# A four-layer graph network: the edge network run one pair of tiles deeper in flight

**Profiler page.** One profiled execution on the slowest core, in us unless ns is written; L12 is line 12 of the kernel. 1 busy time (PEld: TensorE's weight loads), 2 busy tenths in 40 slices (PEclk: granted clock), 3 DMA queues, 4 the chain that ended last, 5 costly groups with the idle time before them and its releaser, 6 DMA issues.

```text
span 3097.9 us, 40944 instructions
## 1 busy us (share of the span) xinstructions
PE 2466.3 (80%) x14103; PEld 1740.8 (56%) x14103; DVE 1194.5 (39%) x3901; ACT 651.0 (21%) x1457; POOL 1304.2 (42%) x1361
## 2 busy tenths in 40 slices
PE   2367777677775999779999988889998378887887
PEld 1144444444443778545555545549998266676666
DVE  7534444344441222235454444441001833333333
ACT  0411111111110111134454434341111200000000
POOL 0554455444445000065555545530000366666664
PEclk7678888888887999989999999999999567887888
DMA  3621111111111323343444433433211133333332
GB/s 97 243 61 51 61 54 56 56 50 62 52 52 39 109 99 105 99 107 103 109 107 104 109 94 98 106 88 112 73 65 34 58 94 100 98 99 99 99 99 73
DMA packets 191712, 269.29 MB, mean 87 GB/s; under 512 B 115891, under 2 KB 138172, under 8 KB 191244
## 3 DMA queue, kind: packets, MB, share of 16 engines
q0 software_dynamic: 58656, 140.66, 16.0%
q1 hardware_dynamic: 132844, 125.92, 13.0%
HBM read 203.52 MB, written 62.93 MB: 86 GB/s over the span
## 4 chain that ended last, share of the span: by engine, by line
PE 50%; another core or an unknown queue 19%; DVE 13%; issue 10%; ACT 7%; DMA 1%; SPq 1%; DVEq 1%; ACTq 0%
PE bank L2758 7%; PE bank L2618 6%; PE bank L2472 5%; PE bank L2470 5%; PE bank L2471 5%; PE bank L2768 3%; ACT arena L2317 3%; DVE arena L2865 3%; PE bank L2603 2%; DVE arena L2864 2%; PE bank L2589 2%; PE bank L2461 2%; PE bank L2737 1%; PE bank L2698 1%
## 5 line engine op out<-in xcount | busy, mean ns | idle before, releaser
L2195 POOL DMA_INDIRECT arena<-table_qd,arena x442 | 424.5, 960 | 642.6 <-DMA arena<-payload 527.1
L2184 POOL DMA_INDIRECT payload<-arena x416 | 408.6, 982 | 442.9 <-DVE arena L2890 313.0
L2472 PE MATMUL bank<-arena 128*128 128x256 bf16 x1875 | 515.1, 275 | 21.2 <-issue 21.1
L2470 PE MATMUL bank<-arena 128*128 128x256 bf16 (+1 forms) x1875 | 510.6, 272 | 23.1 <-issue 21.1
L2471 PE MATMUL bank<-arena 128*128 128x256 bf16 x1875 | 512.6, 273 | 18.4 <-issue 17.9
L2208 POOL DMA_INDIRECT arena<-table_h,arena x416 | 400.6, 963 | 255.8 <-issue 106.3
L2758 PE MATMUL bank<-arena 128*128 128x128 f32 x1664 | 296.6, 338 | 100.8 <-DVE arena L3187 63.1
L2758 PEld LDWEIGHTS bank<-arena 128*128 128x128 f32 x1664 | 262.9, 242 | 164.8 <-DVE arena L3187 84.7
L2461 PE MATMUL bank<-arena 128*128 128x400 bf16 x600 | 192.2, 434 | 186.9 <-ACT arena L2239 142.7
L2618 PE MATMUL bank<-arena 128*64 128x257 f32 (+1 forms) x884 | 244.8, 399 | 84.3 <-ACT arena L2317 44.4
L3034 DVE TENSOR_TENSOR arena<-bank,arena 128x512 f32<-128x512 f32 x221 | 152.3, 689 | 259.0 <-PE bank L2603 101.9
(11 more groups left out here) (239 smaller groups left out, 3263.5 us busy)
## 6 DMA issues: line engine op xcount, KB each, us to landing
arena<-table_a SPq DMA_DIRECT2D x50, 800.0 KB, 4.3
table_a<-arena SPq DMA_DIRECT2D x25, 800.0 KB, 3.7
payload<-arena SPq DMA_DIRECT2D x26, 561.0 KB, 7.5
arena<-payload SPq DMA_DIRECT2D x221, 66.0 KB
arena<-in_payload POOLq DMA_DIRECT2D x52, 264.0 KB, 3.1
arena<-table_qd,arena POOLq DMA_INDIRECT x442
payload<-arena POOLq DMA_INDIRECT x416
arena<-table_h,arena POOLq DMA_INDIRECT x416
```

The costliest lines, as they stand in the source:

```text
L2184: pool.indirect_dma_start(payload, bass.IndirectOffsetOnAxis(ap=place[:, t:t + 1], axis=0), pay[g % 4][:, k * PAYW:(k + 1) * PAYW], None). ...
L2195: pool.indirect_dma_start(entry(s, 196, 452), None, table_qd, bass.IndirectOffsetOnAxis(ap=entry(s, 1, 2, I32), axis=0)).then_inc(s_g[s], 16)
L2470: pe.matmul(to[:, 0:w], counts[:, s, :], h[:, 0:w], start=(s == 0), stop=False)
L2472: mm = pe.matmul(to[:, 0:D], counts[:, s, :], h[:, 514:770], start=False, stop=(s == NT - 1))
```

**Timings so far.**

- time, median of 3 (lowest to highest): 3121.77 us (3113.2 to 3123.1)
- profiled execution: time, span: 3100.05 us, 3097.9 us
- TensorE matmul busy, whole span: 2466.3 us (80%)
- edge stage, 1320 to 2075 us: TensorE busy: 672.66 of 755.00 us, granted clock 0.98
- VectorE, ScalarE, GpSimd busy in that window: 352.35, 330.06, 416.23 us

**Task.**

```python
def _L1_gnn_ref(h, edge_indices, edge_attr, W1, b1, W2, b2, W_ih, b_ih, W_hh, b_hh):
    row, col = (edge_indices[0], edge_indices[1])
    edge_in = jnp.concatenate([h[row], h[col], edge_attr], axis=-1)
    msg = jax.nn.relu(edge_in @ W1.T + b1) @ W2.T + b2
    agg = jax.ops.segment_sum(msg, row, num_segments=h.shape[0])
    gx = agg @ W_ih.T + b_ih
    gh = h @ W_hh.T + b_hh
    xr, xz, xn = jnp.split(gx, 3, axis=-1)
    hr, hz, hn = jnp.split(gh, 3, axis=-1)
    r = jax.nn.sigmoid(xr + hr)
    z = jax.nn.sigmoid(xz + hz)
    n = jnp.tanh(xn + r * hn)
    h_new = (1.0 - z) * n + z * h
    return h_new
...
h = jnp.maximum(_layernorm(x, axis=-1), 0.0)
x = x + _L1_gnn_ref(h, edge_index, edge_attr_64, ...)
```

**Patch.**

`turn`, `match` and `turn_back` run three pairs ahead of the sums in place of two; `pre` and `add_receivers` run two ahead (before: one, and none by VectorE's count), `relu` one ahead. The stages of the gated unit stay behind turn q of each engine's list. Buffers, banks, the ring and all instructions stay as they are.

```diff
@@ direct_scalar
             turn_back(0)
             turn_back(1)
+            turn_back(2)
+            relu(0)
             for q in range(PAIRS2):
-                if q + 2 < PAIRS2:
-                    turn_back(q + 2)
-                relu(q)
+                if q + 3 < PAIRS2:
+                    turn_back(q + 3)
+                if q + 1 < PAIRS2:
+                    relu(q + 1)
                 if q >= BPAIRS:
                     gru_act(q // BPAIRS - 1, q % BPAIRS)
@@ direct_tensor
             turn(0)
             turn(1)
             pre(0)
+            turn(2)
+            pre(1)
             for q in range(PAIRS2):
+                if q + 3 < PAIRS2:
+                    turn(q + 3)
                 if q + 2 < PAIRS2:
-                    turn(q + 2)
-                if q + 1 < PAIRS2:
-                    pre(q + 1)
+                    pre(q + 2)
                 add_up(q)
                 if q >= BPAIRS:
                     gru_pe(q // BPAIRS - 1, q % BPAIRS)
@@ direct_vector
             match(0)
             match(1)
+            match(2)
+            add_receivers(0)
+            add_receivers(1)
             for q in range(PAIRS2):
+                if q + 3 < PAIRS2:
+                    match(q + 3)
                 if q + 2 < PAIRS2:
-                    match(q + 2)
-                add_receivers(q)
+                    add_receivers(q + 2)
                 if q >= BPAIRS:
                     gru_dve(q // BPAIRS - 1, q % BPAIRS)
```

**Effect.** The kernel now needs 5.0% more time.

The changed kernel takes 3274.71 us (median of 10 runs, 3258.45 to 3280.15) against 3118.62 us before: ratio 1.0503, 95% interval 1.0475 to 1.0531, so 157 us slower. The forecast was 54 us faster.

The account below looks back on a forecast made before the run. The prediction took the edge network to be bounded by TensorE's turns plus the waits before its edge sums, not by the gathers. It summed 42 + 12 = 54 us of gain to 3068 us, range 3022 to 3106.

Parts of the forecast that it names:

- The wait of the sums for the ReLU: Edge network: TensorE sat idle 82.7 us before its edge sums, mostly on ScalarE's ReLU; the change removes the ReLU wait.
- An ordinary turn shrinks by 0.29 us: Edge sums start 0.12 + 0.17 us earlier in six of a bucket's nine pairs: 42 us over 24 buckets.
- the other 57 us of idle time: Recorded idle time outside ordinary turns (start, gated-unit stages, table loads); a quarter was to come back, summed as 12 us.
- Nothing is added or taken away: Edge network: the ReLU of pair q moves a whole turn ahead of its sum, into 2.05 us of other TensorE work.
- The later gated unit: VectorE adds receivers before the gates' arithmetic, about 3 us later; ScalarE's sigmoid delays transposes' copy: 1 to 2 us per bucket.
- The strongest way to the other side: Delayed sigmoid, tanh, square root hold ScalarE; TensorE loses over 3 us in each of 24 buckets: about 3140 us; slower 0.07.

Follow-up runs that it names:

- both edits: The changed kernel with match one pair earlier (q+4) and the gated unit's stage in front of add_receivers q+2: 3108.76 us, ratio 0.9844 to the kernel before.

**Why the prediction was wrong.**

The main cause of the loss: in VectorE's list the change moved `add_receivers` (the addition of the receivers' rows to the products) two pairs forward and `match` (the one-hot of senders) only one. The one-hot of pair q+4, without which TensorE may not begin its next turn, then stood behind the receivers of pair q+2, which wait for the products of the turn under way, and behind the gated unit's stage. TensorE's idle time before the transposes went from 0.0 to 183.0 us, 168.7 us of it ended by `match`. VectorE's work, which had run beside TensorE, came into series with it. Two runs pin this down from both sides. With `match` alone put one pair further ahead, the changed kernel went from 5.0% slower than before to 0.94% faster. With `match` alone put one pair later, the kernel before became 5.06% slower, as much as the changed kernel's own loss (5.03%), without any deeper flight.

Point by point:

- *The wait of the sums for the ReLU bounds the stage, and one more pair in flight removes it.* Right. Idle time before the sums went from 82.7 us to nothing.
- *An ordinary turn shrinks by 0.29 us.* Right in kind, and a little small where nothing else was in the way: with `match` earlier and the unit's stage first, turns of 1.95 us were seen, against 2.35 before, so 0.40 less. In the changed kernel itself the turn stayed at 2.29 us, since products, receivers, one-hot and hand-overs add up to that.
- *A quarter of the other 57 us of idle time comes back, 12 us.* A quarter of 57 is 14, a slip of 2 us that changes nothing.
- *Nothing is added or taken away; the ReLU merely moves into other TensorE work.* This is the step that failed. The forecast followed the input of the sums and never asked for the input of the transposes. One look at VectorE's list before and after would have shown it: between `match` and `add_receivers` there were two pairs, and one was left. The trace before also showed `match` as nearly never waited for (8.5 us of weight loads), which says only that its lead sufficed then. The runs showed 183.0 us of idle TensorE in its place, and 78 us of longer busy time with it.
- *The later gated unit costs 1 to 2 us per bucket, through ScalarE's late sigmoid.* This term of the sum was too small. The unit's lateness was seen, its victim was not. VectorE's 2.5 us of gate arithmetic held back the next one-hot, and TensorE sat idle for 3.67 us in that turn of the worst bucket. On average the five turns behind the gates took 22.9 us in place of 14.4, so 8.5 us more per bucket, while the other four turns gained 1.3 us. Moving the unit's stage ahead of `add_receivers` without touching `match` also brought back all of the loss (0.47% faster than before), so the missing lead hurts where it meets the long stages. With `match` early already, the same move was worth 18 us.
- *The strongest way to the other side* had the right turns (the unit's stages) but named ScalarE, asked for a little over 3 us per bucket and ended at 3140 us. It had neither VectorE's one-hot nor the clock in it.
- *Not in the sum: the clock.* In the stage TensorE's idle time grew by 94 us and its busy time by 78 us for the same matmuls, at a mean granted clock of 0.89 in place of 0.98: after the gap of 3.67 us it ran at 0.50, and four products took 1.91 us in place of 1.03. So the clock nearly doubled the bill. It gave back as much: moving the unit alone returned about 170 us, and the busy time of the stage fell by 74 us with the gaps.

The change that the forecast had in mind, with the lead of `match` kept, gained 29 us at the first chip's level and not 54. So the mechanism of the gain was there, and about half of its size.

What stays open is where the other half went. With `match` repaired, VectorE's additions still waited 152.6 us for releases that the profile names no instruction for, and ScalarE's copies show such waits as well; one of these copies now holds the gates' first matmuls back by 24.1 us. The semaphore updates in that trace tell a part. Of the 221 additions 58 began over 1 us after both the recorded end of their products and the end of VectorE's instruction before. Of these, 52 began within 0.06 us of an update of the semaphore that the products raise, and but for four at the stage's start their rows had been asked for about 12 us earlier or more. So it is TensorE's own signal for the products that comes late against their recorded, modelled ends, and not the gathers. Why it comes late, and whether the chip or the records are at fault, no run tells. In the kernel before there are 23 such additions, on the first chip. The kernel with both edits gained 1.56%, close to the 1.73% that was forecast; since the move of the unit was no part of the forecast, that is luck.

**What to carry to other kernels.**

When a software pipeline is made deeper, write down for each engine's list by how many items each producer leads the step that waits, before and after; every lead must survive, also that of producers which no engine waited for before. The long, irregular stages in the list count for this more than the ordinary turn: with one pair of lead the ordinary turn, with 1.0 us of VectorE work, took 2.29 us in place of the 1.95 that were possible, and a turn with 2.5 us of it more had up to 3.67 us of idle time. Where a lead cannot be kept, moving the long stage ahead of the step that waits did nearly as well here (0.47% against 0.94% faster than before). Gaps in TensorE's work let its clock fall: here 94 us more of them came with 78 us more of busy time.

**What was not expected of the hardware.**

TensorE's busy time in the stage went from 682 to 761 us for the same matmuls, at a mean granted clock of 0.98 and 0.89. The longest gap does not tell where the clock falls: 3.67 us in the changed kernel came with 0.50 and 3.00 us, in the kernel with the gated unit's stage moved ahead of `add_receivers`, did not (the products behind it took 1.03 us), but between 1360 and 2240 us the changed kernel's clock fell 32 times, with only five gaps above 3 us; most falls came with gaps of 2.4 to 2.6 us.

In some turns VectorE or ScalarE began over 1 us, and up to 6.9 us with `match` earlier and the unit's stage first, after the recorded end of the matmuls that it waits for, with nothing recorded between. In the changed kernel the products end at 1525.64 and the addition starts at 1526.94, 0.02 us behind the update of the products' semaphore.
